# The experts' second product with its operands exchanged, and a transpose of the sum

## What was changed

The output weights become the standing operand and the scaled hidden activations stream, 512 columns in one matmul for each chunk; the start value (bias times weight) is made in the same way. The sum then has channels on partitions. ScalarE copies it to `yT` in SBUF, TensorE transposes its four 128x128 blocks into the bank psX, and VectorE adds from there. TensorE's wait for these adds moves from the end of `front` to the first `heads_back` of the next attention. The semaphore `y_s` starts from GROUP, so its counts shift by one group.

```diff
--- before.py
+++ after.py
@@ -189,6 +189,7 @@
 
         ct32 = sb("ct32", [P, GROUP, P])
         hid = [sb(f"hid{i}", [P, GROUP * P]) for i in range(AHEAD)]
+        yT = sb("yT", [P, GROUP * P])
         hsc = [sb(f"hsc{i}", [P, GROUP * P]) for i in range(2)]
 
 
@@ -302,6 +303,8 @@
         h_s = sem("h_s", E1 * FC)
         hs_s = sem("hs_s", E1 * FC)
         y_p = sem("y_p", E1 * FC)
+        yt_s = sem("yt_s", 1)
+        yt_p = sem("yt_p", 1)
         y_s = sem("y_s", GROUP)
 
         block = ctx.enter_context(nc.Block())
@@ -346,9 +349,9 @@
                 sp.wait_ge(xa_new, at(g - 1, "xa_new", GROUP))
                 sp.dma_start(X[0][:], rows("x", g * GROUP)).then_inc(x_in, 16)
 
-                sp.wait_ge(y_s, at(g - 1, "y_s", GROUP))
+                sp.wait_ge(y_s, at(g, "y_s", GROUP))
                 sp.dma_start(rows("out", g * GROUP - GROUP), X[4][:]).then_inc(x_out, 16)
-            sp.wait_ge(y_s, at(NG - 1, "y_s", GROUP))
+            sp.wait_ge(y_s, at(NG, "y_s", GROUP))
             sp.dma_start(rows("out", (NG - 1) * GROUP), X[4][:]).then_inc(x_out, 16)
             sp.wait_ge(x_out, 16 + 16 * NG)
 
@@ -547,6 +550,11 @@
                     act.wait_ge(ew_v, at(g, "ew_v", b + 1))
                     nc.scalar.activation(ew[:, b, :], ew0[:, b, :], ACT.Exp).then_inc(ew_s, 1)
 
+            def experts_out(d_):
+
+                act.wait_ge(y_p, at(d_, "y_p", E1 * FC))
+                nc.scalar.activation(yT[:], psS[1][:, 1, :], ACT.Copy).then_inc(yt_s, 1)
+
             def transposed_out(g, w, b):
                 bias = bc[:, b, 2:3] if w == 0 else xb_b[:, 2:3]
                 act.wait_ge(at_p, at(g, "at_p", w * GROUP + b + 1))
@@ -567,7 +575,8 @@
                     nc.scalar.activation(ct32[:], four(psX), ACT.Copy).then_inc(c32_s, 1)
                 hidden(d_, 4, 6)
                 if a is None:
-                    return hidden(d_, 6, E1 * FC)
+                    hidden(d_, 6, E1 * FC)
+                    return experts_out(d_)
                 act.wait_ge(g1_p, at(a, "g1_p", 1))
                 nc.scalar.activation(g1[:], psO[:, 0:GROUP], ACT.Relu, bias=ff_bg1[:, 0:1],
                                      scale=1.0 / TOK).then_inc(g1_s, 1)
@@ -591,6 +600,8 @@
                                              bias=kb_b[:, b, r:r + 1], scale=rmask[:, r:r + 1]).then_inc(k_s, 1)
                 act.wait_ge(v_p, at(a, "v_p", 1))
                 v_copy(0, psO, TOK, v_s)
+                if d_ is not None:
+                    experts_out(d_)
 
             act.wait_ge(fold_s, 3)
             for s in range(STEPS):
@@ -607,6 +618,7 @@
             dve = ve_
             dve.wait_ge(consts, ALL_CONSTS)
             dve.wait_ge(fills, FILLS)
+            dve.sem_inc(y_s, GROUP)
             dve.wait_ge(fold_s, 1)
             nc.vector.tensor_tensor(bo_a[:], psX[:, P:2 * P], brow[:, 0, :], ALU.add).then_inc(fold_s, 1)
             nc.vector.tensor_tensor(kb_c[:], rmask[:], xb_b[:, 1:2].broadcast_to([P, 4]),
@@ -905,11 +917,11 @@
                         group_heads(b, psT[:, 0, b * P:(b + 1) * P], bc[:, b, 0:1], q_s)
                     scale_hidden(d_, LAST + b, min(LAST + b + 1, E1 * FC))
                 if d_ is not None:
-                    dve.wait_ge(y_p, at(d_, "y_p", E1 * FC))
+                    dve.wait_ge(yt_p, at(d_, "yt_p", 1))
 
                     dve.wait_ge(x_out, at(d_, "x_out", 16))
                     for b in range(GROUP):
-                        nc.vector.tensor_tensor(X[4][:, b, :], psS[1][:, 1, b * P:(b + 1) * P], X[3][:, b, :],
+                        nc.vector.tensor_tensor(X[4][:, b, :], psX[:, b * P:(b + 1) * P], X[3][:, b, :],
                                                 ALU.add).then_inc(y_s, 1)
 
             def mixed_weights(g, e):
@@ -1123,6 +1135,7 @@
 
                 if i == 0:
                     pe.wait_ge(kc_s, at(g, "kc_s", 4))
+                    pe.wait_ge(y_s, at(g, "y_s", GROUP))
                 elif i == 2 * GROUP - 1:
                     pe.wait_ge(pt_s, at(g, "pt_s", 2 * UNITS))
                 else:
@@ -1162,11 +1175,8 @@
                     pe.wait_ge(hs_s, at(g, "hs_s", n + 1))
                     if n % FC == FC - 1 and n // FC + 1 < E1:
                         combine(g, n // FC + 1)
-                    for b in range(GROUP):
-                        last = mm(psS[1][:, 1, b * P:(b + 1) * P], hsc[n % 2][:, b * P:(b + 1) * P],
-                                  mo_w2[:, n // FC, n % FC, :], start=False, stop=n == E1 * FC - 1,
-                                  skip_group_check=True)
-                    last.then_inc(y_p, 1)
+                    mm(psS[1][:, 1, :], mo_w2[:, n // FC, n % FC, :], hsc[n % 2][:], start=False,
+                       stop=n == E1 * FC - 1).then_inc(y_p, 1)
 
             def front(a, d_):
 
@@ -1194,9 +1204,7 @@
                     pe.wait_ge(cp_s, at(d_, "cp_s", 1))
                     combine(d_, 0)
                     pe.wait_ge(c32_s, at(d_, "c32_s", 1))
-                    for b in range(GROUP):
-                        mm(psS[1][:, 1, b * P:(b + 1) * P], ct32[:, b, :], mo_b2[:], start=b == 0, stop=False,
-                           skip_group_check=True)
+                    mm(psS[1][:, 1, :], mo_b2[:], ct32[:].rearrange("p b t -> p (b t)"), stop=False)
                 experts(d_, 0, 2)
                 if a is not None:
                     mm(four(psX)[:, :, 0:KEYS], xb_w[:, 1, :], CT[:, :, 0:KEYS]).then_inc(kc_p, 1)
@@ -1234,8 +1242,12 @@
                 if a is not None:
 
                     scores(a, 0, TOK, 0)
-                    if d_ is not None:
-                        pe.wait_ge(y_s, at(d_, "y_s", GROUP))
+                if d_ is not None:
+
+                    pe.wait_ge(yt_s, at(d_, "yt_s", 1))
+                    for b in range(GROUP):
+                        last = nc.tensor.transpose(psX[:, b * P:(b + 1) * P], yT[:, b * P:(b + 1) * P], ident[:])
+                    last.then_inc(yt_p, 1)
 
             for s in range(STEPS):
                 branch_a(0, s, None)
```

## The computation

```python
hmid = jnp.einsum('th,efh->etf', x, w1) + b1[:, None, :]
hmid = jax.nn.gelu(hmid, approximate=False)
y = jnp.einsum('etf,ehf->eth', hmid, w2) + b2[:, None, :]
out = jnp.einsum('eth,te->th', y, combine)
```

## Baseline

| what | value |
|---|---|
| time, median of 3 runs | 2094.95 us (2094.84 to 2101.85) |
| span of the profiled execution | 2090.8 us |
| TensorE matmul busy | 1858.2 us, 89% |
| TensorE weight load busy | 1240.6 us, 59% |
| VectorE busy | 1440.9 us, 69% |
| ScalarE busy | 1266.3 us, 61% |
| second product, matmul passes, 128 columns | 2048, 272.2 us busy, 276 ns each |
| second product, weight loads | 2048, 265.2 us busy, 192 ns each |
| first product, matmul passes, 512 columns | 512, 281.9 us busy, 645 ns each |
| Gelu on ScalarE, 128x512 | 256, 174.4 us busy, 687 ns each |

### One profiled run, no edit

How to read it: one execution, slowest core, us unless ns; L and a number is a source line. 1 busy time by engine, 2 the same in 40 slices (tenths; PEclk the granted TensorE clock), 3 DMA queues, 4 the chain that set the end, 5 groups by cost and what they waited for, 6 DMA issues and landing times.

```text
span 2090.8 us, 38537 instructions
## 1 busy us (share of the span) xinstructions
PE 1858.2 (89%) x12997; PEld 1240.6 (59%) x13060; DVE 1440.9 (69%) x3634; ACT 1266.3 (61%) x2944; POOL 197.5 (9%) x382
## 2 busy tenths in 40 slices
PE   3788999899898999989899898999989899898987
PEld 2556566565665656556565665656556565565655
DVE  2577676776767767676776767767677676767764
ACT  1656657566475765657566565665757556565663
POOL 1010010201001010010100101010010100101000
PEclk8899999999999999999999999999999999999999
DMA  3000000000000000000000000000000000000000
GB/s 115 1 1 20 0 0 19 0 19 0 0 19 0 19 0 0 19 0 19 0 19 0 0 19 0 19 0 0 19 0 19 0 19 0 0 19 0 6 1 6
DMA packets 36647, 21.05 MB, mean 10 GB/s; under 512 B 11128, under 2 KB 35856, under 8 KB 36368
## 3 DMA queue, kind: packets, MB, share of 16 engines
q1 hardware_dynamic: 36624, 20.76, 3.6%
HBM read 16.56 MB, written 4.19 MB: 10 GB/s over the span
## 4 chain that ended last, share of the span: by engine, by line
issue 83%; POOL 7%; PE 6%; DVE 2%; ACT 1%; SPq 1%; POOLq 1%; DMA 0%; another core or an unknown queue 0%; DVEq 0%; ACTq 0%
PE psS L939 4%; POOL rstd L387 3%; POOL XB L392 2%; POOL ve L385 1%; SPq L327 0%; PE psT L1095 0%; DMA mo_b<-in_mo_b 0%; POOL ve L375 0%; PE psO L939 0%; PE psT L939 0%; PE psX L939 0%; ACT pr L541 0%; DVE nm L780 0%; DVE wc L923 0%; POOLq L386 0%
## 5 line engine op out<-in xcount | busy, mean ns | idle before, releaser
L939 PE MATMUL psS<-km,qg 128*128 128x480 f32 (+1 forms) x1024 | 492.9, 586 | 23.8 <-ACT pr L544 23.5
L780 DVE TENSOR_REDUCE nm<-psS 128x8 f32<-128x1024 f32 (+1 forms) x256 | 304.1, 1188 | 131.8 <-PE psS L939 130.0
L472 ACT ACTIVATE pt<-psT 128x1024 f32<-128x1024 f32 (+1 forms) x256 | 263.1, 1028 | 165.8 <-PE psT L1095 165.5
L541 ACT ACTIVATE pr<-psS,nm 128x120 f32<-128x120 f32 (+1 forms) x1024 | 289.8, 374 | 103.9 <-DVE nm L785 88.3
L939 PEld LDWEIGHTS psS<-mo_w,hsc 128*128 128x128 f32 x2048 | 265.2, 192 | 83.4 <-issue 69.8
L939 PE MATMUL psS<-XD,mo_w 128*128 128x512 f32 x512 | 281.9, 645 | 11.0 <-ACT hid L443 8.6
L443 ACT ACTIVATE hid<-psS,mo_b 128x512 f32<-128x512 f32 x256 | 174.4, 687 | 182.3 <-PE psS L939 182.0
L939 PEld LDWEIGHTS psS<-km,qg 128*128 128x128 f32 x1024 | 186.9, 192 | 156.3 <-issue 117.3
L1095 PEld LDWEIGHTS psT<-ident,pr 128*120 128x120 f32 (+1 forms) x2048 | 235.2, 140 | 73.3 <-issue 69.9
L939 PE MATMUL psS<-mo_w,hsc 128*128 128x128 f32 x2048 | 272.2, 276 | 3.9
L1095 PE MATMUL psT<-ident,pr 128*120 128x128 f32 (+1 forms) x2048 | 266.7, 273 | 4.2 <-ACT pt L472 4.2
(11 more groups left out here) (174 smaller groups left out, 2351.6 us busy)
## 6 DMA issues: line engine op xcount, KB each, us to landing
X<-in_x SPq DMA_DIRECT2D x16, 256.0 KB, 3.6
out_x<-X SPq DMA_DIRECT2D x16, 256.0 KB, 2.3
ctx_in<-in_ctx SPq DMA_DIRECT2D x16, 240.0 KB, 3.3
msk_in<-in_mask SPq DMA_DIRECT2D x16, 240.0 KB, 3.4
mo_w<-in_mo_w SPq DMA_DIRECT2D x2, 1024.0 KB
ff_w<-in_ff_w SPq DMA_DIRECT2D x1, 768.0 KB
sel<-in_sel SPq DMA_DIRECT2D x1, 512.0 KB
xa_w<-in_xa_w SPq DMA_DIRECT2D x1, 256.0 KB
```

The lines of the kernel that those rows point to most:

```text
L472: nc.scalar.activation(pt[n % 2][0:nk], psT[0:nk].rearrange("p a (h t) -> p (a h) t", t=P), ACT.Copy).then_inc(pt_s, 1)
L541: nc.scalar.activation(pr[n % 2][:, 4 + r, 0:nk], psS[n % 2][:, 1, r * nk:(r + 1) * nk], ACT.Exp, bias=nm[:, n // 2, h:h + 1])
L780: nc.vector.tensor_reduce(m.rearrange("p (a h) -> p a h", a=2), src, AX_X, ALU.max, negate=True).then_inc(nm_s, 1)
L939: return nc.tensor.matmul(out, lhsT, rhs, start=start, stop=stop, **kw)
```

## Timing with the edit

The kernel now needs 1.5% more time.

The kernel after takes 2130.15 us (median of 4 runs, 2126.88 to 2131.47) against 2094.89 us of before: ratio 1.0154, 95% interval 1.0134 to 1.0173. It is slower by 35 us, or 2.2 us for each of the 16 groups. The medians of before in the experiments lie between 2099 and 2104 us, so kernels are compared by their ratios to the runs of before beside them.

A forecast was written before the change was run, and what follows sets the result against it. It took TensorE and VectorE to share the bound in the front. Per group +1.7 - 0.4 = +1.3 us, times 16 +21 us, about +19 with part of the start-up absorbed: 2114 us, 8 times in 10 between 2100 and 2126.

The forecast's parts named there:

- The turned product saves little: In the front: turning a product round saves about 0.04 us of TensorE, counted as 0.4 us per group.
- the 0.6 us of 16 products: In the front: the most that turning sixteen products could save per group, where VectorE does not hold the saving back.
- The rival: In the products: each turned one saves 0.20 us, so 1.5 us gained per group, 2071 us; faster by over 0.5%: chance 0.07.
- The tail of copy, transposes and adds: At the border with the next attention: serial steps move its first maximum from 1089.08 to about 1090.8, 1.7 us later.
- TensorE has nothing else to do: At the next attention's start: only the second unit's scores remain, so the delay reaches the end; sum +1.3 us per group.

## Looking back

### Why the prediction was wrong

The kernel after takes 2130.15 us. The prediction was 2114 us, between 2100 and 2126. The direction was right, the size was not: +19 us forecast, +35 measured.

The main cause of the loss is that VectorE waits for the transposed sum ahead of the next attention's first maximum. That puts the maximum 1.42 us later in each group, and the delay costs more than its own length, because it also moves TensorE's stretches at the half clock to places where TensorE sets the pace. Two kernels show it. With all of the change in place and only VectorE's four adds moved behind the first two maxima, the time was 0.9957 of before instead of 1.0154. With nothing of the change, but one VectorE instruction that no other needs and that delays the maximum by 1.34 us, it was 1.0180 of before: 36.8 us more, where the delays alone are 16 x 1.34 = 21.4 us.

Point by point:

- *The turned product saves little, 0.4 us a group, as its weight loads were hidden.* Right. In undisturbed groups the front went from 28.97 to 28.58 us, 0.39 less, and 0.07 us was saved behind it. The turned products alone gave 0.9958 of before, with the sum read as before. The 0.4 was a choice between nothing and the 0.6 us of 16 products, so that it came so close is partly luck.
- *The rival: a product costs its mean busy time (1.06 us), so 0.20 us is saved in each.* Wrong. The busy time counts the drain of a burst: 1.05 us for eight passes, and the next instruction starts 0.90 us after their start.
- *The tail of copy, transposes and adds delays the first maximum by 1.7 us.* Right in kind, too large: 3.34 us instead of 1.92 from the scores to the maximum, so 1.42. The step added whole durations (0.75 + 0.69 + 0.63 + 0.88 us) and handovers. From start to start the same steps take 0.53, 0.76, 0.70 and 0.80 us, because the next step starts while the last one drains.
- *TensorE has nothing else to do, so the delay reaches the end, and the sum is +1.3 us a group.* This step failed. The delay did reach the end, and the path alone gives 1.42 - 0.39 - 0.07 = +0.96 us a group, about +15 us. The trace has this by itself: groups of the kernel after without any half clock took 127.2 us, against 126.27 for most groups before, +0.93. The sum had no term for the clock, as if each group would keep its half-clock stretch where it was. The measured loss is 35 us, 2.2 us a group (2.44 between the profiled executions, 126.52 to 128.96), so 1.2 to 1.5 us a group, the larger part, is TensorE at 1.2 GHz in the wrong places: 7 of 14 fronts were slow, 30.1 us or more instead of 28.58, and 4 attentions took about 81.1 instead of 79.2. In one such front the two passes of a hidden product took 1.71 us from start to start instead of 0.86.

How the clock comes into it: the kernel before has a stretch at a granted clock of 0.59 in its routing, while VectorE is busy 3.04 of 3.20 us, so there it costs little (an estimate from groups with and without it is 0.06 us). In the kernel after, TensorE had been busy 2.44 of 4.00 us ahead of the products, and a stretch at 0.57 followed in them. In the same place of the kernel before it had been busy 2.29 of 4.00 us, and the clock stayed at 1.00. With only the 1.34 us of VectorE delay added to the kernel before, TensorE's instructions unchanged, 12 of 14 fronts had this and a group took 129.9 us instead of 126.5. With only the products turned, and no delay, it was 3 of 14. So where the half clock falls depends on the timing of the group, and the transposes that the change gives TensorE are not needed to move it. The Trainium skill, "TensorE: Matmul & The Clock Gate", section "What's actually happening", says that the half rate is the default, that a monitor of recent activity releases it, and that this monitor runs freely and does not start with the kernel. The delay alone agrees with that: the same instructions at shifted times met the half clock elsewhere. It does not single this reason out, as TensorE's waits moved with the delay too.

It also is no local cost that can be mended where it shows. Take the kernel before with the tail alone added to it (copy, four transposes and the adds behind them, products in their old form): every front was slow, and it took 2139.9 us. With twelve filler transposes in TensorE's waits at the front's start the slow fronts were gone from all groups, yet it took 2141.7 us: the half clock came at the start of the attention, which grew from 79.53 to 81.14 us. There TensorE had been busy for 1.96 of 4.00 us.

Left open: why groups of such different kernels have the same length, 129.7 us with the tail alone, with tail and filler, and in most groups with the 1.34 us delay alone (with turned products and that delay they alternate between 129.1 and 130.3), and so how much a delay of another length would cost. The delays seen were 0.81 us and 1.34 to 1.42 us; none shows where the jump begins.

### What to carry to other kernels

When an epilogue gains steps across engines, look at what stands behind it in the waiting engine's program order, here the first maximum of the next stage. Four adds that nothing needed soon made the ratio 1.0154 as placed, and 0.9957 once they stood behind two maxima. Price a matmul or a chain by starts from one to the next, not by busy time or durations. Where a loop has a stretch of half clock in each round, find out whether another engine hides it: a small delay can move it onto the path. Here 1.34 us of delay cost 2.3 us a group.

### What the runs showed of the hardware

- The time at the half clock does not tell its price. The kernel after with its four adds moved behind two maxima had a mean granted clock of 0.971 and took 0.9957 of before; the kernel after had 0.972 and took 1.0154.
- A VectorE delay of 0.81 us, with TensorE's program unchanged, gave slow fronts in exactly every other group (30.45 and 28.97 us in turn). One of 1.34 us gave them in 12 of 14.
- Groups of one and the same kernel show the price: the kernel after took 127.2 us for a group without half clock and 129.2 to 129.8 us for one with it.
- A VectorE operation of 128x1536 from SBUF took 1.81 us and one of 128x2048 2.34 us, where the kernel's own four operations of 128x384 in a row take 2.2 us for the same 1536 columns. The first two give an estimate of 1.04 ns a column and 0.2 us for each instruction. By it one of 128x384 takes 0.61 us, and the profile's mean for these is 610 ns, so four short ones cost more than a long one of as many columns.
